# A graph network's second layer: tile 193 of the rows by dst fetched by SyncE instead of GpSimd, and root operations moved among those for y in the drain of the node stage

**Profile.** The page is one execution under the profiler, slowest core; times in us unless marked ns, Lnnn a source line. Parts: engine busy times, 40 slices in busy tenths (PEclk is TensorE's granted clock), DMA queues, the critical chain, the costliest instruction groups (busy, mean ns, idle before and its releaser), DMA issues. The chain is left out here.

```text
span 1972.7 us, 26381 instructions
## 1 busy us (share of the span) xinstructions
PE 1119.8 (57%) x5213; PEld 691.3 (35%) x5213; DVE 945.0 (48%) x4243; ACT 688.8 (35%) x1523; POOL 935.0 (47%) x978
## 2 busy tenths in 40 slices
PE   2211149993111289989999884111477761257774
PEld 1100025551000158767877673000233330123331
DVE  1000014441000028878989888101487861068896
ACT  0000014541000024757777666200244430034443
POOL 7777700006777340333434433777233357644444
PEclk9555569997555579978998886555788985579996
DMA  4222216663111033645555553322243431123341
GB/s 113 63 59 58 55 56 185 189 188 86 48 48 48 29 99 108 198 153 179 180 181 190 182 171 113 91 59 58 61 116 98 104 91 46 43 66 108 107 117 39
DMA packets 179806, 206.38 MB, mean 105 GB/s; under 512 B 110572, under 2 KB 124846, under 8 KB 179739
## 3 DMA queue, kind: packets, MB, share of 16 engines
q1 hardware_dynamic: 140709, 159.21, 26.1%
q0 software_dynamic: 31168, 45.88, 9.7%
q10 hardware_dynamic: 7862, 0.67, 0.3%
HBM read 101.29 MB, written 77.64 MB: 91 GB/s over the span
## 5 line engine op out<-in xcount | busy, mean ns | idle before, releaser
L460 POOL DMA_INDIRECT rows<-agg_d,dst_at x194 | 184.6, 951 | 332.8 <-DMA agg_d<-node_work 239.0
L441 POOL DMA_INDIRECT agg_d<-rows,put_at x196 | 188.3, 961 | 291.3 <-issue 256.1
L482 POOL DMA_INDIRECT out<-rows,put_at x196 | 190.8, 974 | 169.2 <-ACT rows L762 102.5
L475 POOL DMA_INDIRECT node_work<-agg_d,src_i x193 | 182.5, 946 | 178.8 <-DMA x_in<-node_work 123.3
L871 DVE SCALAR_TENSOR_TENSOR ps<-hidden,ps 96x512 f32<-96x512 f32 x49 | 33.9, 692 | 416.1 <-ACT hidden L706 232.2
L544 PE MATMUL ps<-hidden,mW2s 97*96 97x512 f32 x98 | 62.8, 728 | 295.4 <-ACT hidden L691 220.1
L432 POOL DMA_INDIRECT rows<-in_x,src_i x195 | 188.6, 967 | 63.6 <-issue 60.8
L624 PE MATMUL ps<-nT,Wks 96*96 96x512 f32 x98 | 64.9, 749 | 225.2 <-issue 109.1
L727 ACT ACTIVATE node_work<-node_work,nshift,nscale 128x96 f32<-128x96 f32 x392 | 145.5, 454 | 71.1 <-DVE nshift L994 64.5
L772 ACT ACTIVATE nT<-ps 96x512 f32<-96x512 f32 x99 | 56.5, 589 | 244.5 <-remote 138.9
L493 PE MATMUL ps<-ident,x_in 128*96 128x128 f32 x588 | 83.1, 278 | 80.4 <-DMA ea<-in_edge_attr 53.9
(11 more groups left out here) (152 smaller groups left out, 2467.1 us busy)
## 6 DMA issues: line engine op xcount, KB each, us to landing
agg_d<-zeros SPq DMA_DIRECT2D x40, 480.0 KB
x_in<-in_x SPq DMA_DIRECT2D x49, 384.0 KB
node_work<-agg_d SPq DMA_DIRECT2D x49, 384.0 KB
agg_d<-node_work SPq DMA_DIRECT2D x49, 384.0 KB
out<-node_work SPq DMA_DIRECT2D x49, 384.0 KB
mask<-cont_d SPq DMA_DIRECT2D x49, 208.0 KB
ein<-rows SPq DMA_DIRECT2D x49, 192.0 KB
mask<-cont_d SPq DMA_DIRECT2D x49, 192.0 KB
```

The costliest lines, as they stand in the source:

```text
L441: pool.indirect_dma_start(agg_d, rows_at(put_at, g, j), rows[:, g * EJ + j, :], None).then_inc(agg_added[g % 2][j], 16)
L460: pool.indirect_dma_start(rows[:, g * EJ + j, :], None, x1_d, rows_at(dst_at, g, j)).then_inc(xd_gathered[g % 3][j], 16)
L475: pool.indirect_dma_start(ahead[:, g % AHEAD, j, :], None, x1_d, rows_at(src_i, g, j)).then_inc(x1s_gathered[g % 2][j], 16)
L482: pool.indirect_dma_start(out, rows_at(put_at, g, j), rows[:, g * EJ + j, :], None, bounds_check=N - 1, oob_is_err=False).then_inc(out_sca ...
```

**Starting point.**

| what | us |
|---|---|
| time, median of 3 runs | 1958.1 (1955.27 to 1963.75) |
| the profiled execution's own time | 1974.57 |
| its span | 1972.7 |
| edge stage, node stage, attention stage (about) | 0 to 700, 700 to 1240, 1240 to 1973 |
| GpSimd busy, 1300 to 1350 us | 37.80 of 50 |
| GpSimd busy, 1350 to 1400 us | 30.19 of 50 |
| GpSimd busy, 1450 to 1500 us | 18.78 of 50 |
| GpSimd busy, 1650 to 1700 us | 36.65 of 50 |
| VectorE busy, 1650 to 1700 us | 6.25 of 50 |
| VectorE busy, 1850 to 1900 us | 44.02 of 50 |
| SyncE's wait for ScalarE's rows in the last step | 7.9 |

**Computes.**

```python
N, E, D = 50000, 25000, 96            # nodes, edges, features; src, dst: [E], sorted by dst
# layer 0
edge_input = concatenate([x[src], edge_attr_32], -1)
messages = gelu(edge_input @ mW1 + mb1) @ mW2 + mb2
gates = sigmoid(gelu(edge_input @ gW1 + gb1) @ gW2 + gb2)
aggregated = segment_sum(messages * gates, dst, N)
h = x + gelu(concatenate([x, aggregated], -1) @ uW1 + ub1) @ uW2 + ub2
x1 = layernorm(x + (layernorm(h) * ln_g + ln_b))
# layer 1, 8 heads of 12
Q, K, V = x1 @ Wq + bq, x1 @ Wk + bk, x1 @ Wv + bv
score = exp(clip((K[src] * Q[dst] / sqrt(12) * (edge_attr_96 @ We + be)).sum(per head), -5, 5))
h_out = segment_sum(V[src] * score, dst, N) / (segment_sum(score, dst, N) + 1e-6)
out = layernorm(x1 + h_out)
```

**Patch.** In the draining node steps VectorE no longer does eight root operations ahead of y: one goes behind each operation for y, and the following six and two scales behind the operations that measure y. (In the two draining steps without y the same operations stand in the same series.) Tile 193 by dst goes from GpSimd to SyncE: GpSimd issues one gather less, and SyncE fetches 464 rows: 32 before step 0, and then nine a step in steps 0 to 47.

```diff
--- before.py
+++ after.py
@@ -37,7 +37,8 @@
 ETILES = EGROUPS * EJ
 TQ = 96
 TFULL, TTAIL = E // P, E % P
-TAIL, TSTEP = 2 * (P + TTAIL), 8
+TAIL_D, TAIL_S = 2 * P + TTAIL, P + TTAIL
+TAIL, TFIRST, TSTEP = TAIL_D + TAIL_S, 32, 9
 NJ = 8
 NROWS = P * NJ
 NGROUPS = -(-N // NROWS)
@@ -129,7 +130,7 @@
         dst_at = sb("dst_at", [P, EGROUPS, EJ], I32)
 
         rows = sb("rows", [P, EGROUPS * EJ, D])
-        tail = sb("tail", [1, 2, P + TTAIL], I32)
+        tail = sb("tail", [1, TAIL], I32)
         tail_rows = sb("tail_rows", [P, 2, D])
         tail_x = sb("tail_x", [1, TTAIL], I32)
         tail_a = sb("tail_a", [1, ASTEPS * 4], I32)
@@ -282,8 +283,8 @@
             tile_load(dst_r, dst, 0, index_loaded)
             tile_load(next_r, dst, 1, index_loaded)
             sp.dma_start(bounds[:], bounds_c).then_inc(index_loaded, 16)
-            sp.dma_start(tail[0:1, 0, :], dst[TFULL * P - P:E].rearrange("(a p) -> a p", a=1)).then_inc(tail_loaded, 16)
-            sp.dma_start(tail[0:1, 1, :], src[TFULL * P - P:E].rearrange("(a p) -> a p", a=1)).then_inc(tail_loaded, 16)
+            sp.dma_start(tail[0:1, 0:TAIL_D], dst[TFULL * P - 2 * P:E].rearrange("(a p) -> a p", a=1)).then_inc(tail_loaded, 16)
+            sp.dma_start(tail[0:1, TAIL_D:], src[TFULL * P - P:E].rearrange("(a p) -> a p", a=1)).then_inc(tail_loaded, 16)
             sp.dma_start(spare[:], spare_c).then_inc(spare_loaded, 16)
 
 
@@ -362,10 +363,15 @@
 
 
             def tail_row(k, node):
-                end, n = divmod(k, P + TTAIL)
-                t, p = divmod(n, P)
-                to = tail_rows[p:p + 1, t, :] if end else rows[p:p + 1, TFULL - 1 + t, :]
+                t, p = divmod(k if k < TAIL_D else k - TAIL_D, P)
+                to = rows[p:p + 1, TFULL - 2 + t, :] if k < TAIL_D else tail_rows[p:p + 1, t, :]
                 sp.dma_start(to, x1_d[bass.DynSlice(node, 1), :]).then_inc(tail_gathered, 16)
+
+            def tail_part(a, b):
+                _, nodes = nc.values_load_multi_w_load_instructions(tail[0:1, a:b], engines=[mybir.EngineType.SP], min_val=0, max_val=N - 1,
+                                                                 skip_runtime_bounds_check_because="src and dst hold rows of x")
+                for n, node in enumerate(nodes):
+                    tail_row(a + n, node)
 
             sp.wait_ge(tail_loaded, 32)
             sp.wait_ge(tail_set, 1)
@@ -373,13 +379,14 @@
                 sp.wait_ge(x1_stored[t], slot_total(t))
                 for j in range(EJ):
                     sp.wait_ge(agg_added[t][j], slot_total(t))
-            tail_list = tail[:, :, :].rearrange("a k n -> a (k n)")
+            for k in range(0, TFIRST, 8):
+                tail_part(k, k + 8)
             for g in range(EGROUPS):
                 s = g % 2
                 last = g == EFULL
                 if g >= 2:
                     sp.wait_ge(ops_turned, (g - 1) * 3)
-                for j in range(EJ - 2 if last else EJ):
+                for j in range(EJ - 3 if last else EJ):
                     sp.wait_ge(xd_gathered[g % 3][j], g // 3 * 16 + 16)
                 if last:
                     sp.wait_ge(tail_gathered, 16 * TAIL)
@@ -396,12 +403,9 @@
                 else:
                     sp.dma_start(x1s[:, g % XSLOTS, :, :], ahead[:, g % AHEAD, :, :]).then_inc(x1s_loaded[g % XSLOTS], 16)
                     sp.dma_start(ea[:, s, :, :], ea96[g * EROWS:(g + 1) * EROWS, :].rearrange("(j p) f -> p j f", p=P)).then_inc(ea_loaded[s], 16)
-                k = g * TSTEP
+                k = TFIRST + g * TSTEP
                 if k < TAIL:
-                    _, nodes = nc.values_load_multi_w_load_instructions(tail_list[0:1, k:k + TSTEP], engines=[mybir.EngineType.SP], min_val=0, max_val=N - 1,
-                                                                     skip_runtime_bounds_check_because="src and dst hold rows of x")
-                    for n, node in enumerate(nodes):
-                        tail_row(k + n, node)
+                    tail_part(k, min(k + TSTEP, TAIL))
                 sp.wait_ge(cont_stored, 48)
                 if g >= 2:
                     sp.wait_ge(cscanned, g - 1)
@@ -454,7 +458,7 @@
                     pool.wait_ge(xd_gathered[g % 3][0], g // 3 * 16)
                 for s in range(2):
                     pool.wait_ge(x1_stored[s], needs[g % NEEDS][s])
-                for j in range(EJ - 2 if g == EFULL else EJ):
+                for j in range(EJ - 3 if g == EFULL else EJ):
                     if g >= 3 and j:
                         pool.wait_ge(xd_gathered[g % 3][j], g // 3 * 16)
                     pool.indirect_dma_start(rows[:, g * EJ + j, :], None, x1_d, rows_at(dst_at, g, j)).then_inc(xd_gathered[g % 3][j], 16)
@@ -959,9 +963,7 @@
                         if j == NJ - 1:
                             b.then_inc(h_measured, 1)
                         norm(j)
-                else:
-                    for k in range(NJ):
-                        norm(k)
+                draining = not inner and i >= NGROUPS
                 with_y = inner or 2 <= i < NGROUPS + 2
                 halves = lambda t: t[:, s, :].rearrange("p (b j f) -> p b j f", b=2, f=D)
                 if with_y:
@@ -976,14 +978,17 @@
                         b = dve.scalar_tensor_tensor(y[:, s, at], hg[:, s, at], nscale[:, 1 - s, 0, j:j + 1], xb[:, s, at], ALU.mult, ALU.add)
                         if j == NJ - 1:
                             b.then_inc(y_made, 1)
-                    if j in (2, 5):
+                    if draining:
+                        norm(j)
+                    elif j in (2, 5):
                         norm(NJ + j // 3)
                 if inner or i < NGROUPS:
                     if with_y:
                         dve.wait_ge(y_made, i - 1)
                     dve.tensor_tensor(rows_of(xb, s), x_in[:, q, :].rearrange("p (j f) -> p j f", j=NJ), lnbb[s], ALU.add).then_inc(xb_made, 1)
                     dve.tensor_tensor(halves(hg), two_banks(4 + 2 * s).rearrange("p b (j f) -> p b j f", f=D), lng4, ALU.mult).then_inc(hg_made, 1)
-                norm(NJ + 2)
+                if not draining:
+                    norm(NJ + 2)
 
                 done = root_base(i) + NORM_OPS
 
@@ -1005,7 +1010,9 @@
                         b = dve.bn_stats(bn[:, 1, j, :], y[:, s, j * D:(j + 1) * D])
                         if j == NJ - 1:
                             b.then_inc(y_measured, 1)
-                    if j < 3:
+                    if draining:
+                        norm(NJ + j) if j < 6 else scales(j - 6)
+                    elif j < 3:
                         norm(NJ + 3 + j)
                     elif j < 5:
                         scales(j - 3)
```

**Estimate beforehand.** The prediction took SyncE to pace attention, with row cost depending on GpSimd. Its terms, +20 us up to step 24, +16, -8 and -4, were summed to +24 to +28 us: 1983 us, 80% range 1960 to 2003.

**After the run.** Slower: a run takes 2.3% more time than it did.

The changed kernel takes 2007.3 us (median of 10 runs, 1991.2 to 2032.7) where the kernel before takes 1957.9 us in 10 runs beside it: ratio 1.0233, 95% interval 1.0196 to 1.0270, or about +46 us. The ratio leaves out executions in a slower state, two of the changed kernel among them (2028.4 and 2032.7 us), so it gives less than the 49 us between the medians.

What follows compares the result with a forecast made beforehand.

Steps and rivals of the forecast that it cites:

- SyncE paces attention: Attention stage: SyncE sets the pace, with almost no wait between a step's last row fetch and the next step's first load.
- The 32 rows ahead of step 0: Attention start: from 1243.86 us, 32 SyncE rows need about four times 30 us plus index loads; step 0 near 1376 us.
- the head start of 33 us: Attention: step 0 expected near 1376 us, where step 4 began at 1409.58 us before; a gain of 33 us.
- four steps not yet done, 39 us: Attention: step 0 opens where step 4 did before, so four steps at 9.8 us each remain, costing 39 us.
- A ninth row costs 0.6 us a step: Attention, early steps: one more SyncE row in each of 24 steps costs 24 x 0.6 = 14 us.
- GpSimd's burst of scatters stays as long: Attention: GpSimd's second burst, of scatters, keeps its length after the change.
- Later steps lose 16 us: Attention behind GpSimd's second burst: about 14 steps pay 0.65 us, six formerly without rows about 1.1 us: +16 us.
- The wait for ScalarE's rows gives 8 us back: Near the end of attention: SyncE's 7.9 us wait for ScalarE's rows mostly vanishes, -8 us.
- The drain saves 4 us: Node stage's drain: moving eight serial root operations from between y operations may save 2 us in each of two steps.
- strongest way to the other side: Attention: extra rows fall into GpSimd's gaps, VectorE paces later steps; about 1952 us. No own chance; faster overall 0.10.

**Why the prediction was wrong: a load of indices that no longer starts at a multiple of 16 bytes.**

**The main cause.** The kernel became 2.33% (about 46 us) slower, and about 28 us of that come from nine indices a step where there were eight. SyncE loads a step's indices from a list in SBUF into registers. Eight a step put every list at a multiple of 32 bytes, nine (36 bytes) put three of four lists off a multiple of 16, and the load of a step's list took 2.33 us (median of steps 4 to 23) instead of 0.96 us. SyncE sets the pace of attention, so steps 4 to 24 went from 9.81 to 10.85 us. With the same 464 rows, nine a step and each list moved to a multiple of 16 bytes the loads took 1.16 us and the whole kernel was only 0.89% slower than before (interval 0.56 to 1.21%). The other way round, the kernel before with its list moved by 4 bytes and nothing else had loads of 2.1 us and became 1.24% slower (0.67 to 1.82%). The remaining 17 us are, by subtraction, the 128 further rows with their indices and about 2 us of drain; no run tried the rows by themselves.

Times in us from the last store of x1:

| | before | after | after, lists on 16 bytes | before, list 4 bytes further |
|---|---|---|---|---|
| step 4 opens | 171.1 | 177.3 | 173.7 | 172.0 |
| step 24 opens | 367.3 | 394.4 | 378.7 | 383.5 |
| step 48 opens | 685.1 | 727.0 | 703.6 | 702.7 |
| the span ends | 734.2 | 770.0 | 747.0 | 752.0 |

With the drain alone changed, whose attention stage is that of the kernel before, the same four were 171.3, 365.2, 687.3 and 737.8 us: differences of some 4 us between columns are within what two traces of one stage show.

Point by point:

- *That SyncE paces attention, and that more rows on it make the kernel slower:* right. From 1330 us to the opening of step 48, SyncE's waits come to 8.0 us in all before and 4.7 us after.
- *The 32 rows ahead of step 0 take about four times 30 us, so that step 0 opens near 1376 us, as GpSimd's first burst ends; the head start of 33 us and four steps not yet done, 39 us, make +6 us:* the size was wrong, the +6 us came out by another way. The rows took 50.7 us, about half of the first sixteen at 0.4 us each. Step 0 opened 61.0 us behind the last store of x1 instead of the forecast 137.5, and two steps then ran at 51 and 45 us while SyncE was still slow. Step 4 opens 6 us later than before; that this agrees is in part luck.
- *A ninth row costs 0.6 us a step in steps 0 to 24, 14 us in all:* **the step that failed.** Steps 4 to 24 lost 1.04 us each. With lists on 16 bytes, row and ninth index cost 0.44 us a step; the other 0.60 us is the long load. So the term of 14 us measured 21 us in steps 4 to 24 alone. The sum priced a row by the rows' own lines and took the load of indices as unchanged, although nine a step alters where each list starts.
- *GpSimd's burst of scatters stays as long:* right. Steps 24 to 28 took 140.2 us before and 140.6 us after.
- *Later steps lose 16 us (0.65 us for a ninth row, 1.1 us where no rows were):* near, by luck. Between the openings of steps 28 and 48 +14.4 us were measured (177.6 to 192.0), but with lists on 16 bytes only 7.1 us: rows and indices cost less than forecast, and the long loads, which the sum did not have, made up for it.
- *The wait for ScalarE's rows gives 8 us back:* too much. The wait went from 7.9 to 3.4 us.
- *The drain saves 4 us:* the sign was wrong. y of a draining step waits for ScalarE's x1, 1.75 to 2.19 us in the two steps that have one. The eight root operations that stood ahead of y cost nothing, since they ran in that wait; moved behind it they lengthened the drain from 23.5 to 25.8 us, and with the drain alone changed the time did not move (ratio 1.0020, 0.9988 to 1.0053).

Forecast were 1983 us and at most 2003. The long loads (28 us) and the drain's sign (6 us) are more than the excess of 21 us (46 instead of 25); other terms had been put too high, as the late steps show. Without the long loads the changed kernel took 1976 us.

The forecast's strongest way to the other side, about 1952 us, does not follow from the terms named for it: 33 us of head start and 4 of the drain, less 39 for four steps, leave 1960 us, and 1952 only if the 8 us of ScalarE's wait count too. Nor did it come about: SyncE's steps grew in both stretches, from 9.81 to 10.85 us in steps 4 to 24 and from 9.06 to 9.66 us in steps 29 to 41.

Why a long load costs the late steps less than the early ones can be read from the traces, though no run tried it. SyncE's rows are slow beside GpSimd's scatters: in steps 29 to 41 of the kernel before, 52 of the 91 distances between rows of a step begin within 2 us of a scatter's start and average 0.98 us, the other 39 average 0.41 us. There GpSimd mostly begins its scatters within 2 us of a step's opening, so a load that is 1.28 us longer runs beside them and the rows begin later: with the list 4 bytes further only 33 of the 91 begin that near, and the eight rows took 4.38 us instead of 5.59. In steps 4 to 23 GpSimd's gathers come later, mostly 3 to 8 us behind the opening, and the long load moves rows into them: 122 of 140 distances begin that near instead of 83.

**What to carry to other kernels.**

When a step's share of a list changes, look at where each share now starts, not only at how long it is: pad shares of indices that go into registers so that each starts at a multiple of 16 bytes, as in the run that took 28 us back. On a queue that sets the pace, price a change by all instructions of a step, register loads included, which the merged timeline leaves out; gaps between its lines show them. Before moving work "into" another loop, see whether it already fills a wait where it stands.

**What the runs showed of the hardware that was not expected.**

The time of a register load of SyncE from SBUF depends on where the list starts, outside GpSimd's bursts; in the three steps inside the second burst (25 to 27) the loads off a multiple of 16 bytes showed about 0.70 us too. Eight indices took 0.96 us (median) with starts at multiples of 32 bytes and 2.09 us with starts 4 bytes further; nine took 1.16 us with starts at multiples of 16 bytes (48 apart) and mostly 2.0 to 2.8 us off them. Per index that is 0.12 to 0.13 us against 0.26 us. The Trainium skill, page "Runtime: NRT & Kernel Launch", section "Instruction fetch mechanics", has a register load at about 200 ns a register even in bulk, for loads from HBM; by that an estimate for eight would be 1.6 us, and the loads here, from SBUF, lie below it when aligned and above it when not.

SyncE's slowness under GpSimd's gathers does not start or end with them. In the changed kernel GpSimd issued without a pause from 1225.43 us, and many of SyncE's first rows still took 0.4 us; from about 1250 us on most of its instructions, register moves too, took about 0.7 or 1.4 us. GpSimd's burst ended at 1360 us:

```profile
1358.97 0.94 POOL L479 DMA_INDIRECT node_work<-agg_d,src_i  x1 [0.30 <-issue]
1381.35 0.94 POOL L479 DMA_INDIRECT node_work<-agg_d,src_i  x1 [21.43 <-DMA x_in<-node_work]
```

SyncE stayed slow until about 1377 us, 17 us longer, and GpSimd sat idle meanwhile for want of SyncE's copy. What holds SyncE up in that time was not tried.
